# Moving sigmoid conversion to GpSimd and gate rounding to VectorE in a quantised gated FFN

### What is the reference?

```python
def act_qdq(x):
    scale = jnp.maximum(jnp.max(jnp.abs(x)) / 32767.0, 1e-12)
    return jnp.clip(jnp.round(x / scale), -32768.0, 32767.0) * scale
def fixed_qdq_u16(x):
    return jnp.clip(jnp.round(x * 65536.0), 0.0, 65535.0) / 65536.0

x = act_qdq(x)
up = act_qdq(x @ lpbq_dequant(w_up).T)          # 768 columns
gate = act_qdq(x @ lpbq_dequant(w_gate).T)
sig = fixed_qdq_u16(jax.nn.sigmoid(gate))
gate = act_qdq(gate * sig)
o = act_qdq(gate * up)
out = residual + o @ lpbq_dequant(w_down).T
```

### Which lines change?

VectorE rounds all gate tiles to int16 (tiles 0 and 1 at once, tile t + 2 behind the product of tile t); ScalarE and GpSimd round none. GpSimd converts the sigmoids of tiles 0 to 6, each from the third part on after the product of the part before it; VectorE converts only those of tile 7, which is now in two halves. The maximum of the unrounded last gate tile stands behind tile 0's products instead of ahead of them. Six up maxima stay ahead of the maximum of the gate product. VectorE takes the absolute values of two tiles of h (1 and 2) among the up maxima instead of one (2). ScalarE takes those of tiles 0 and 3 to 6, each ahead of an up copy and not behind it, and those of tile 7 in quarters between the |up| half tiles.

```diff
-    POOL_TILES = 2
-    HABS_AFTER_COPY = {0: 17, 1: 18, 3: 20, 4: 21, 5: 22, 6: 22}
-    HABS_AFTER_UABS = {7: 6}
-    HABS_AFTER_UMAX = {2: 19}
-    ABS_ORDER = [*HABS_AFTER_COPY, *HABS_AFTER_UABS]
+    VECTOR_TILES = (0, 1, 2, 3, 4, 5, 6, 7)
+    SCALAR_TILES = ()
+    HABS_AFTER_COPY = {0: 16, 3: 19, 4: 20, 5: 21, 6: 22}
+    LAST_HABS_AFTER = (3, 6, 9, 12)
+    HABS_AFTER_UMAX = {1: 12, 2: 15}
+    ABS_ORDER = [*HABS_AFTER_COPY]
...
-        parts = [(0, 0, HALF), (0, HALF, HALF)] + [(t, 0, TI) for t in range(1, T)]
+        parts = [(0, 0, HALF), (0, HALF, HALF)] + [(t, 0, TI) for t in range(1, T - 1)] + [(T - 1, 0, HALF), (T - 1, HALF, HALF)]
+        upto = [sum(p[0] <= t for p in parts) for t in range(T)]
...
-            pool.wait_ge(kg_ok, 1)
-            for n in range(POOL_TILES + 1):
-                pool.tensor_scalar(rpart(n), gpart(n), col(K_G), -1.0, ALU.mult, ALU.mult).then_inc(gint2_ok, 1)
+            for n in range(upto[T - 2]):
+                pool.wait_ge(sig_ok, n + 1)
+                if n >= 2:
+                    pool.wait_ge(h_ok, n)
+                pool.tensor_scalar(gpart(n).bitcast(I32), gpart(n), SIG_STEPS, SIG_STEPS - 1.0, ALU.mult, ALU.min)\
+                    .then_inc(sigq_ok, 1)
...
             pool.wait_ge(kh_ok, 1)
-            for t in range(T - 2):
+            for t in range(T):
                 round_h(t)
             pool.wait_ge(ku_ok, 1)
-            round_u(0)
-            round_h(T - 2)
-            round_u(1)
-            round_h(T - 1)
-            for t in range(2, T):
+            for t in range(T):
                 round_u(t)
...
             while ups < T * NPAIR:
-                copy_up(ups)
-                ups += 1
                 for t, after in HABS_AFTER_COPY.items():
                     if after == ups:
                         abs_h(t)
+                copy_up(ups)
+                ups += 1
...
-                for i, after in HABS_AFTER_UABS.items():
-                    if after == n + 1:
-                        abs_h(i)
+                if n in LAST_HABS_AFTER:
+                    lo = TI // 4 * LAST_HABS_AFTER.index(n)
+                    act.wait_ge(hq_ok, T - 1)
+                    act.wait_ge(habs_ok, len(ABS_ORDER))
+                    act.activation(habs(T - 1)[:, lo:lo + TI // 4], gtile(T - 1)[:, lo:lo + TI // 4], ACT.Abs, scale=col(K_H))\
+                        .then_inc(habs_ok, 1)
...
-            take_top(T - 1)
-            dve.wait_ge(gtop_ok, T)
-            dve.reduce_max(top[:, T:T + 1], top[:, 0:T], AX.X).then_inc(top_ok, 1)
+            dve.wait_ge(neg_ok, 1)
+
+            def round_gate(n):
+
+                dve.tensor_scalar(rpart(n), gpart(n), col(NK_G), 1.0, ALU.mult, ALU.mult).then_inc(gint2_ok, 1)
+
+            for n in range(upto[1]):
+                round_gate(n)
...
             def take_h(n):
                 gt = gpart(n)
-                dve.wait_ge(sig_ok, n + 1)
-                dve.tensor_scalar(gt.bitcast(I32), gt, SIG_STEPS, SIG_STEPS - 1.0, ALU.mult, ALU.min).then_inc(sigq_ok, 1)
-                dve.wait_ge(sigq_ok, n + 1)
+                if n < upto[T - 2]:
+                    dve.wait_ge(sigq_ok, n + 1)
+                else:
+                    dve.wait_ge(sig_ok, n + 1)
+                    dve.tensor_scalar(gt.bitcast(I32), gt, SIG_STEPS, SIG_STEPS - 1.0, ALU.mult, ALU.min).then_inc(sigq2_ok, 1)
+                    dve.wait_ge(sigq2_ok, n - upto[T - 2] + 1)
                 dve.tensor_tensor_reduce(out=gt, in0=gt.bitcast(I32), in1=rpart(n), scale=1.0, scalar=0.0,
                                          op0=ALU.mult, op1=ALU.max, accum_out=mx2[:, n:n + 1]).then_inc(h_ok, 1)
 
             taken = 0
-            take_h(0)
             for t in range(T):
-                take_h(t + 1)
+                for n in range(upto[t - 1] if t else 0, upto[t]):
+                    take_h(n)
+                if t == 0:
+                    take_top(T - 1)
+                    dve.wait_ge(gtop_ok, T)
+                    dve.reduce_max(top[:, T:T + 1], top[:, 0:T], AX.X).then_inc(top_ok, 1)
+                if 1 < t + 2 < T and t + 2 in VECTOR_TILES:
+                    dve.wait_ge(h_ok, upto[t])
+                    for n in range(upto[t + 1], upto[t + 2]):
+                        round_gate(n)
                 while taken < UMAX_BY_TILE[t]:
                     take_umax(taken)
                     taken += 1
```

More of the change, by code:

```diff
@@ L209, in adaln_ffn_kernel @@
         kg_ok, kh_ok, ku_ok = sem("kg_ok"), sem("kh_ok"), sem("ku_ok")
-        gint2_ok = sem("gint2_ok")
+        gint2_ok, sigq2_ok = sem("gint2_ok"), sem("sigq2_ok")
         gint_ok, sig_ok, sigq_ok, h_ok = (sem(n) for n in ("gint_ok", "sig_ok", "sigq_ok", "h_ok"))
@@ L466, in round_gate @@
             def round_gate(t):
-                act.wait_ge(h_ok, t)
-                act.activation(rpart(t + 1), gpart(t + 1), ACT.Copy, scale=col(NK_G)).then_inc(gint_ok, 1)
+                act.wait_ge(h_ok, upto[t - 2])
+                act.activation(gring[t % 2], gtile(t), ACT.Copy, scale=col(NK_G)).then_inc(gint_ok, 1)
             def gate_sigmoid(n):
                 t = parts[n][0]
-                if t < POOL_TILES:
-                    act.wait_ge(gint2_ok, n + 1)
+                if t in VECTOR_TILES:
+                    act.wait_ge(gint2_ok, sum(p[0] in VECTOR_TILES for p in parts[:n + 1]))
                 else:
-                    act.wait_ge(gint_ok, t - POOL_TILES + 1)
+                    act.wait_ge(gint_ok, SCALAR_TILES.index(t) + 1)
                 if t == T - 1:
@@ L491, in _ @@
             act.wait_ge(neg_ok, 2)
-            gate_sigmoid(0)
             for t in range(T):
-                gate_sigmoid(t + 1)
+                for n in range(upto[t - 1] if t else 0, upto[t]):
+                    gate_sigmoid(n)
                 while ups < UPS_BY_TILE[t]:
@@ L497, in _ @@
                     ups += 1
-                if POOL_TILES <= t + 1 < T:
+                if t + 1 in SCALAR_TILES:
                     round_gate(t + 1)
@@ L765, in _ @@
                     dve.wait_ge(habs2_ok, list(HABS_AFTER_UMAX).index(t) + 1)
+                if t == T - 1:
+                    dve.wait_ge(habs_ok, len(ABS_ORDER) + 2 * (n % 2) + 2)
                 dve.wait_ge(uabs_ok, n + 1)
```

### What did one profiled run look like?

One profiled execution on the slowest core, in us unless ns is written; L12 is line 12 of the kernel. 1 busy time (PEld: TensorE's weight loads), 2 busy tenths in 40 slices (PEclk: granted clock), 3 DMA queues, 4 the chain that ended last, 5 costly groups with the idle time before them and its releaser, 6 DMA issues. The chain is left out here.

```text
span 377.9 us, 3146 instructions
## 1 busy us (share of the span) xinstructions
PE 321.7 (85%) x958; PEld 167.3 (44%) x958; DVE 273.2 (72%) x325; ACT 197.3 (52%) x180; POOL 100.5 (27%) x62
## 2 busy tenths in 40 slices
PE   7987686899999999999999999940017999999997
PEld 6655463844444444444444334410016444444445
DVE  0397999999996657569996889988798855555111
ACT  2354765613332433419999987888984433333300
POOL 0456635103940000023000006829991000000000
PEclk9898999999999999999999999995555999999999
DMA  5994000000000000000423300053460033333221
GB/s 158 370 330 174 1 0 1 2 2 0 0 0 0 0 0 0 2 1 42 196 95 167 167 0 0 2 203 131 167 254 24 1 111 111 111 111 107 85 87 56
DMA packets 11581, 30.85 MB, mean 82 GB/s; under 512 B 1048, under 2 KB 6960, under 8 KB 10800
## 3 DMA queue, kind: packets, MB, share of 16 engines
q1 hardware_dynamic: 11568, 30.70, 22.3%
HBM read 20.21 MB, written 10.49 MB: 81 GB/s over the span
## 5 line engine op out<-in xcount | busy, mean ns | idle before, releaser
L921 PE MATMUL ps<-ubuf,wuT 128*128 (+1 forms) x192 | 84.0, 594 | 0.9 <-ACT ubuf L464 0.9
L921 PE MATMUL ps<-ubuf,gbuf 128*128 128x512 f32 (+1 forms) x192 | 83.1, 593 | 0.7 <-DVE ubuf L668 0.7
L966 PE MATMUL ps<-ubuf,wdT 128*128 128x512 f32 x168 | 74.0, 603 | 1.0 <-ACT ubuf L532 1.0
L921 PEld LDWEIGHTS ps<-ubuf,wuT 128*128 128x128 f32 x192 | 35.9, 190 | 47.3 <-issue 44.6
L441 ACT ACTIVATE gbuf<-ps 128x1024 f32 (+1 forms) x24 | 24.6, 1023 | 60.8 <-PE ps L921 60.8
L921 PEld LDWEIGHTS ps<-ubuf,gbuf 128*128 128x128 f32 x192 | 36.1, 190 | 44.9 <-issue 44.4
L966 PEld LDWEIGHTS ps<-ubuf,wdT 128*128 128x128 f32 x168 | 32.5, 194 | 41.9 <-issue 41.4
L554 DVE TENSOR_REDUCE mx<-gbuf (+1 forms) x24 | 28.7, 1214 | 20.4 <-ACT gbuf L441 20.4
L822 PE MATMUL ps<-ident 128*128 128x128 f32 x90 | 15.6, 343 | 29.7 <-DVE mx L769 28.0
L351 POOL TENSOR_SCALAR gbuf<-gbuf,sc 128x3072 int16<-128x3072 f32 x8 | 22.6, 2825 | 58.1 <-DVE sc L574 55.8
L791 DVE SCALAR_TENSOR_TENSOR gbuf<-ps,sc,gbuf 128x1024 f32<-128x1024 f32 x7 | 9.0, 1284 | 38.8 <-PE ps L966 38.8
(11 more groups left out here) (94 smaller groups left out, 428.5 us busy)
## 6 DMA issues: line engine op xcount, KB each, us to landing
up_spill<-ubuf SPq DMA_DIRECT2D x4, 1536.0 KB, 5.0
gbuf<-in_x SPq DMA_DIRECT2D x8, 512.0 KB, 6.1
gbuf<-in_x_turned SPq DMA_DIRECT2D x8, 512.0 KB, 3.7
out<-gbuf SPq DMA_DIRECT2D x7, 512.0 KB, 2.9
ubuf<-up_spill SPq DMA_DIRECT2D x2, 1536.0 KB, 7.9
gbuf<-up_spill SPq DMA_DIRECT2D x4, 768.0 KB, 5.4
gbuf<-in_L_cond_down_w SPq DMA_DIRECT2D x8, 128.0 KB, 4.2
gbuf<-in_L_cond_up_w SPq DMA_DIRECT2D x8, 128.0 KB, 4.3
```

The costliest lines, as they stand in the source:

```text
L921: ins = pe.matmul(ps[:, j, :], wT[:, I * c + P * j:I * c + P * (j + 1)], ubuf[:, bass.ds(TE * position + S * c, S)], start=c == 0, stop=c ...
L966: ins = pe.matmul(ps[:, 2 * s + c, :], wdT[:, H * j + P * c:H * j + P * (c + 1)], oq32[s][:, S * j:S * (j + 1)], start=j == 0, stop=j == I ...
```

### How fast was the old version?

| | before |
|---|---|
| median of 3 runs | 380.56 us (379.33 to 380.92) |
| profiled execution, its own time / span | 379.64 / 377.9 us |
| TensorE matmul busy | 321.7 us (85%) |
| VectorE busy | 273.2 us (72%) |
| ScalarE busy | 197.3 us (52%) |
| GpSimd busy | 100.5 us (27%) |
| maximum of the gate projection spread, factor ready | 167.7 us |
| last product of the gate stretch ends | 227.6 us |
| factor of h ready | 229.4 us |
| factor of up ready | 255.0 us |
| first / last product of half tiles | 256.8 / 287.1 us |
| down projection starts | 290.9 us |

### What was predicted before the run?

The prediction took the gate stretch's serial chain of product, rounding and conversion, 8.15 us a tile, to set the pace. Its sum: 380.6 + 8 (later gate maximum) + 3.3 (absolute tile) - 0.4 = 391.5 us, range 385 to 397.

### What happened to the run time?

New time over old: 1.173, so slower.

The changed kernel took 445.78 us (median of 4 runs, 445.04 to 446.39) against 379.94 us before: a ratio of 1.173, 95% interval 1.169 to 1.177, so 66 us slower. The profiled execution took 445.63 us with a span of 443.8 us.

What follows compares the result with a forecast made beforehand.

Steps and rivals of the forecast that it cites:

- The step that failed: Gate stretch, tiles 0 to 6: GpSimd's conversion of a full-size tile was put at 2.83 us.
- The formula of the prediction: Gate stretch, one tile: product 3.36, rounding 1.76, conversion 2.83 and handovers about 0.2 us in series, 8.15 us.
- That rounding and conversion do not overlap: Gate stretch: VectorE's rounding and GpSimd's conversion, released by the same product, run one after the other, 1.76 and 2.83 us.
- The forecast case that VectorE comes first at the handover: Gate stretch, after each product: VectorE's rounding goes before GpSimd's conversion, up maximum hidden under the conversion; 8.15 us a tile.
- The start of the gate stretch: GpSimd in the first chain and the large top maximum behind tile 0 lose some 3 us; gate maximum 8 us later.
- The stage behind it: Behind the gate stretch: two absolute tiles on VectorE instead of one add 3.3 us before the products; quarters remove 2.44 us idle.
- The way to the other side: Gate stretch: rounding and conversion overlap, tiles 6.4 us apart, gate maximum 4 us earlier, end near 378.5 us; chance of faster 0.06.
- the case that GpSimd always wins the handover: Gate stretch: up maximum and rounding both follow GpSimd's conversion, 1.2 us more per tile, 5 in all; no chance given.

### Why was the prediction wrong?

Forecast were 391.5 us, in a range of 385 to 397; measured were 445.78 us. The direction was right, the size was not.

**The step that failed** is the cost of GpSimd's conversion, one term of the time of a tile. It was put at 2.83 us, taken from GpSimd's rounding of the same size. That row is a multiply and a multiply; the conversion is a multiply and a min, which no row of the kernel before shows on GpSimd. It takes 10.4 us. This is the main cause of the measured outcome: with the min replaced by a multiply by 1.0 and nothing else changed, the kernel took 391.02 us and not 445.78, that is 54.8 us less. A min put into another GpSimd instruction of the kernel before, its values unchanged, raised that from 2.83 to 10.59 us. The Trainium skill (GPSIMD Engine Reference, 4.1 Engine selection) calls elementwise add, multiply and max with one input on GpSimd roughly line-rate. The trace agrees for the multiply (2.75 us for 3,072 values a partition); that speed could not be carried over to the min, which took 10.4 us.

**The slow conversion counted in full** because of where it stands. It waits for the product of the part before it, and the next product waits for it, so nothing covers it but one maximum over a block of the up projection (1.21 us); VectorE was idle for 9.29 us in three of the tiles. Such a tile costs 3.36 us for the product, 1.82 for the rounding and 10.4 for the conversion, and the products were measured 15.63 us apart. The formula of the prediction (product, rounding, conversion, handovers, nothing overlapping) was right with another number in it: with 2.6 to 2.8 us for the conversion it gives about 8 us, and the kernel without the min showed 7.87.

**That rounding and conversion do not overlap** was forecast from one conversion on VectorE that took 3.09 us beside a running GpSimd instruction and ended just after it. It holds: in the changed kernel a rounding on VectorE that began at 190.30 us, 3.2 us after a GpSimd conversion had begun, ended at 199.21 us, 1.62 us after it; it took 8.91 us and not 1.82. The other way round, a conversion on GpSimd that began at 219.39 us, beside a rounding on VectorE from 219.27 to 221.09 us, lasted 12.08 us, and 10.4 of them lie behind the end of that rounding. The Trainium skill (SBUF — State Buffer, SBUF: two separate sides) states that VectorE, in the mode that uses two ports or with two inputs in SBUF, and a GpSimd instruction that reads SBUF contend for a shared pair of ports under an exclusive lock, and that whoever starts first keeps it for the whole instruction. These durations agree with it; one VectorE instruction on a single value a partition does not, as it got through 2.6 us before GpSimd's instruction ended, and there the measurement decides. The forecast case that VectorE comes first at the handover was the usual one, and tiles 2 and 7 the exceptions: the rounding for tile 2 begins 3.2 us late because of the maximum of the last gate tile (3.35 us) ahead of it, and in tile 7 GpSimd slipped in between the two halves (12.21 us for both, against 1.95 us). With the min out of the way only tile 7 was left, and it brought the product behind it 8.89 us after the one before and not 7.87: 1.0 us more, where the forecast had put 1.2 us a tile on this order.

**The start of the gate stretch** was to lose 3 us and the stretch 8. With the min out of the way it lost 2.2 us at the start (to the end of tile 1's product, 19.63 against 17.46 us) and 6.8 us in all (66.7 against 59.9 us). The term was 1.2 us too large, most of it in the start (0.8 us). The products of tiles 1 to 6 lay 40.6 us apart, against 40.7 forecast: 7.87 us a tile was less than the 8.15 forecast, but tile 6 with its 8.89 us, and one of 8.14 us, made up for it. That the kernel without the min came out 0.5 us from the 391.5 us forecast is in part luck: its gate factor came 1.4 us later than before (169.1 against 167.7 us), for which the forecast had no term.

**The stage behind it** was sized well: the added tile of absolute values on VectorE cost 3.3 us as forecast (28.9 against 25.6 us from the factor of h to the factor of up), and taking ScalarE's last absolute values in quarters gave back 0.4 us (31.8 against 32.2 us). One gap of 2.44 us went and four of about 0.5 us came.

**The way to the other side**, rounding and conversion overlapping for 378.5 us, did not occur; even with the fast conversion of 2.75 us they stood behind one another. By its own terms that case comes to 380.6 - 4 + 3.3 - 0.4 = 379.5 us, and the case that GpSimd always wins the handover to 6 us over five tiles and not 5; neither slip bears on the outcome.

**Without the slow min** the change would have lost as well: 391.02 us against 380.17. ScalarE set the pace of a tile before, at 7.45 us, with VectorE idle for 1.16 us of it. With all conversions and all gate roundings on VectorE and none on GpSimd, VectorE had no idle time and needed 8.05 us, and the kernel took 392.14 us: the work freed on ScalarE was more than made up by the work loaded on VectorE.

### What carries over to other kernels?

A duration is safely carried from one instruction to another only where engine, size and also both operations are the same; for an operation that the trace doesn't show on that engine, the range must hold the case that it is several times slower (3.8 times here). A min on GpSimd should be timed by itself before it is put into a loop, or be left on the engine that does it faster (1.75 us on VectorE against 10.4 us here). And handing work to GpSimd gains little where the two engines alternate in one chain and block each other besides: even with the fast conversion on GpSimd the kernel took 391.02 us, and with it on VectorE 392.14 us.

### What did the runs show that was not expected?

The second operation of a GpSimd instruction with one tensor input made its time 3.8 times as long: 3,072 values a partition took 2.75 to 2.83 us with multiply and multiply, 10.4 to 10.6 us with multiply and min, whether the result was int32 or int16 and whether the multiplier was a constant or came from memory. Multiply and add took 1.475 us for 1,536 values. No other second operation was run.

A VectorE instruction on one value a partition was caught as well. With two inputs in SBUF, it took 0.16 us with GpSimd idle, 2.52 us in the kernel without the min, and in the changed kernel:

```profile
236.82 7.71 DVE L756 SCALAR_TENSOR_TENSOR mx<-top,topi 128x1 f32<-128x1 int32 x1
```

GpSimd's instruction of that moment began at 235.02 us and ended at 247.10, so VectorE was let through 2.6 us before its end, while the rounding that began at 190.30 us ended 1.62 us after its GpSimd instruction, about the time that it needs by itself (1.82 us). In the kernel without the min it was let through at the end (208.95 us). Why it differs was not tried.
